# Attention inside a conditioned transformer block: fp32 probabilities as moving operand, and stacking from SBUF to SBUF

### Which function is being tuned?

```python
x = xn * (1.0 + scale) + shift                      # conditioned RMS norm, per core x is 512 x 512
nx = _ada_rmsnorm(x, time_emb, ...)
q = (nx @ wq + bq).reshape(b, s, 16, 32)            # k and v in the same way
q = q * c + _rotate_half(q) * si                    # k in the same way
scores = jnp.einsum('bshd,bthd->bhst', q, k) / jnp.sqrt(32.)
probs = jax.nn.softmax(scores, axis=-1)
attn = jnp.einsum('bhst,bthd->bshd', probs, v).reshape(b, s, 512)
x = x + attn @ wo + bo
nx = _ada_rmsnorm(x, time_emb, ...)
return x + (gelu(nx @ w_gate) * (nx @ w_up)) @ w_down
```

### What was edited?

The product with v is turned round. v stays fp32 and becomes the stationary operand, 64 columns for each head (32 of v and 32 ones, which give the sum of the probabilities in 32 equal rows); the fp32 probabilities move, 512 columns at a time. Two heads are done together, the even one into rows 0 to 63 of one PSUM bank and the odd one into rows 64 to 127, in alternating instructions. The output then lies with features on the partitions, so that it needs no transpose; the sums are turned with VectorE's 32x32 transposes, inverted, turned back and multiplied in once for four heads. The three pairs of PSUM banks become six single banks, so maxima and exponentials work on 512 columns each. Stacking goes from SBUF to SBUF, six DMAs for each of the four groups of q and k, the high half's first.

```diff
@@ sync: stacking @@
-                sp.wait_ge(q_lo, 2 * (n + 1))
-                sp.dma_start(split_dram[n].rearrange("(c p) a s -> p c (a s)", c=2),
-                             qhl[:, n % 2, :, :, :].rearrange("p c a s -> p c (a s)")).then_inc(q_out, 16)
-                sp.wait_ge(q_out, 16 * (n + 1))
-                for block_row, part in enumerate((0, 1, 0) if m == "k" else (0, 0, 1)):
-                    sp.dma_start(dst[block_row * HD:(block_row + 1) * HD, r * HP:(r + 1) * HP, :],
-                                 split_dram[n, :, part, :].rearrange("(d h) s -> d h s", h=HP)).then_inc(stacked, 16)
+                for part, made in ((0, q_hi), (1, q_lo)):
+                    for c in range(2):
+                        sp.wait_ge(made, 2 * n + c + 1)
+                        for block_row, of in enumerate((0, 1, 0) if m == "k" else (0, 0, 1)):
+                            if of != part:
+                                continue
+                            at = block_row * HD + c * (HD // 2)
+                            sp.dma_start(dst[at:at + HD // 2, r * HP:(r + 1) * HP, :], qhl[:, n % 2, c, part, :]).then_inc(stacked[n], 16)
@@ tensor: product with v @@
+def block_probs(b):
+    return [(2 * (b // 2) + c, 2 * (b % 2) + k) for k in range(2) for c in range(2)]
-            def probs_v(h):
-                ps, filled = ring_turn("pv", h)
-                pe.wait_ge(p_lo_first, 2 * h + 2)
-                pe.wait_ge(p_lo_second, 2 * h + 2)
-                for s in range(TT):
-                    for k in range(TT):
-                        for a in range(2):
-                            mm = nc.tensor.matmul(ps[:, s * VW:(s + 1) * VW], probs[:, h % 2, a, k * S + s * P:k * S + (s + 1) * P],
-                                                  v[:, k, h, :], start=(k == 0 and a == 0), stop=(k == TT - 1 and a == 1))
+            def probs_v(b):
+                i = b // 2
...
+                for h, k in block_probs(b):
+                    pe.wait_ge(*bank_read("probs", h, k))
+                for h, k in block_probs(b):
+                    at = 2 * HD * (h % 2)
+                    mm = nc.tensor.matmul(ring[0][at:at + 2 * HD, :], v[:, k, i, HD * (h % 2):HD * (h % 2 + 2)], probs[:, slot(h, k), :], start=(k == 0), stop=(k == TT - 1))
+                mm.then_inc(pv_done, 1)
@@ tensor: loop @@
+            for b in range(H):
...
+                for t, (h, k) in enumerate(block_probs(b)):
+                    scores("probs", h, k)
+                    if b + LEAD < H:
+                        scores("max", b + LEAD, t)
...
+                if b:
+                    probs_v(b - 1)
@@ scalar @@
-                nc.scalar.activation(p32[:, j, :].rearrange("p (k s) -> p k s", k=2), pairs[n][:, :, :], ACT.Exp, scale=1.0 / SQRT_HD).then_inc(exp_done(h, j)[0], 1)
...
-                nc.scalar.activation(probs[:, h % 2, 0, 2 * j * S:(2 * j + tiles) * S].rearrange("p (k s) -> p k s", k=tiles), pairs[n][:, 0:tiles, :],
-                                     ACT.Exp, scale=1.0 / SQRT_HD).then_inc(pair_free[n], 1)
+                nc.scalar.activation(probs[:, slot(h, k), :], bank[n], ACT.Exp, scale=1.0 / SQRT_HD).then_inc(bank_free[n], 1)
+            def copy_pv(i):
+                act.wait_ge(pv_done, 2 * i + 2)
+                for c in range(2):
+                    h = 2 * i + c
+                    at = HD * (h % HT)
+                    nc.scalar.copy(osb[at:at + HD, h // HT, :], ring[0][3 * HD * c:3 * HD * c + HD, :]).then_inc(o_copied, 1)
@@ vector @@
-                nc.vector.tensor_tensor(lo, p32[:, j, 0:S], hi, ALU.subtract).then_inc(p_lo_first, 1)
-                nc.vector.tensor_tensor(osb[:, :, h * HD:(h + 1) * HD], ps[:, :, 0:HD], pvl[:, h % 2, :, :], ALU.add).then_inc(ring_free[k], 1)
+                    nc.vector.transpose(den_turned[at:at + HD, :], ring[0][HD * (c + 1):HD * (c + 2), :]).then_inc(den_turn, 1)
+                nc.vector.reciprocal(rden[:, :], den_turned.rearrange("p (b j) -> p b j", j=HD)[:, :, 0]).then_inc(den_inverse, 1)
+                nc.vector.transpose(den_inv.rearrange("p (b j) -> p b j", j=HD),
+                                    rden[:, :].rearrange("p (b o) -> p b o", o=1).to_broadcast([P, S // HD, HD])).then_inc(den_set, 1)
@@ gpsimd @@
-                nc.gpsimd.tensor_tensor(probs[:, h % 2, 1, keys], p32[:, j, S:2 * S], probs[:, h % 2, 0, keys], ALU.subtract).then_inc(p_lo_second, 1)
+                nc.gpsimd.tensor_tensor(osb[:, g, :], osb[:, g, :], den_inv, ALU.mult).then_inc(o_set, 1)
```

More of the change, by code:

```diff
@@ L30 @@
 SQRT_HD = float(HD) ** 0.5
-LN_SCALE = 8 * 0.6931471805599453
 MAGIC = 12582912.0
-VW = 2 * HD + 1
+SLOTS = 8
+BANKS = 6
 PARTS = [(0, 0), (0, 1), (1, 0)]
@@ L80, in after_step @@
 def after_step(h):
-    uses = [("mt", g) for g in MT_STEP if MT_STEP[g] == h]
-    uses += [("ot", k) for k in range(len(OT_STEP)) if OT_STEP[k] == h]
-    return uses
+    return [("mt", g) for g in MT_STEP if MT_STEP[g] == h]
 AFTER_QK = [("v", 0, 0), ("v", 0, 1), ("t2", 0), ("max", 0, 0), ("max", 0, 1), ("max", 1, 0), ("v", 1, 0), ("max", 1, 1), ("v", 1, 1),
@@ L95 @@
 WO_STEP = {H - 3: [(0, 0), (0, 1)], H - 2: [(1, 0), (1, 1)]}
-OT_STEP = [HT * (g + 1) + 2 for g in range(KT - 1)]
+PV_STEP = {2 * i + 2: i for i in range(H // 2 - 1)}
+OUT_STEP = {HT * (g + 1) + 1: g for g in range(KT - 1)}
 def ring_turns():
@@ L102, in ring_turns @@
     for i, use in enumerate(ring_uses()):
-        k = i % 2 if use[0] == "proj" else 0 if use[0] in ("v", "pv") or use == ("ssq", 0) else 1
+        k = i % 2 if use[0] == "proj" else 0 if use[0] == "v" else 1
         at[use] = (k, count[k])
         count[k] += 1
-    return at
-RING = ring_turns()
+    return at, count
+RING, RING_USES = ring_turns()
 T1_WHOLE = 3
@@ L114, with bank_uses, bank_turns @@
 W_ORDER = [1, 0, 2, 3]
[L115 to L125, removed]
-    return uses
[L129 to L133, removed]
+FOUR_BANKS = H - HT
+def block_probs(b):
+    return [(2 * (b // 2) + c, 2 * (b % 2) + k) for k in range(2) for c in range(2)]
+def bank_uses():
+    uses = [("max", h, t) for h in range(LEAD) for t in range(TT)]
+    for b in range(H):
+        for t, (h, k) in enumerate(block_probs(b)):
+            uses.append(("probs", h, k))
+            if b + LEAD < H:
+                uses.append(("max", b + LEAD, t))
+    return uses
+def bank_turns():
+    uses = bank_uses()
+    n = uses.index(("probs", *block_probs(FOUR_BANKS)[0]))
+    count, at = [0] * BANKS, {}
     for i, use in enumerate(uses):
-        k = i % 3 if i < n else (i - n) % 2
+        k = i % BANKS if i < n else (i - n) % (BANKS - 2)
         at[use] = (k, count[k])
@@ L138, in pair_turns, with slot @@
     return at, count
[L141 to L147, removed]
+BANK, BANK_USES = bank_turns()
+def slot(h, k):
+    b = 2 * (h // 2) + k // 2
+    return (4 * b + block_probs(b).index((h, k))) % SLOTS
 GU = turns([(u, f) for f in range(FT) for u in "gu"], 4)
@@ L267, in ring_read, with bank_read @@
             return ring_free[k], before + 1
[L269 to L274, removed]
+        def bank_read(*use):
+            k, before = BANK[use]
+            return bank_free[k], before + 1
         def vec(name):
@@ L371, in _ @@
             inverse(0)
+            pool.wait_ge(emb_done, 1)
+            nc.gpsimd.memset(v[:, :, :, HD:2 * HD], 1.0).then_inc(memory_set, 1)
             inverse(1)
[L374 to L385, removed]
-                nc.gpsimd.tensor_tensor(probs[:, h % 2, 1, keys], p32[:, j, S:2 * S], probs[:, h % 2, 0, keys], ALU.subtract).then_inc(p_lo_second, 1)
             def negated_maxima(g):
                 heads = slice(g * HT, (g + 1) * HT)
[L391 to L394, removed]
+                pool.wait_ge(*bank_read("max", g * HT + HT - 1, TT - 1))
+                nc.gpsimd.tensor_scalar(nmf[:, :, :], mx[:, heads, :].rearrange("p h t -> p t h"), -1.0, None, ALU.mult).then_inc(nm_step, 1)
                 pool.wait_ge(memory_set, 2)
@@ L399, in negated_maxima, with divide @@
                 nc.gpsimd.tensor_tensor(nm[:, :, heads, 1], nmf[:, :, :], nm[:, :, heads, 0], ALU.subtract).then_inc(nm_set, 1)
+            def divide(g):
+                pool.wait_ge(den_set, g + 1)
+                pool.wait_ge(o_copied, HT * (g + 1))
+                nc.gpsimd.tensor_tensor(osb[:, g, :], osb[:, g, :], den_inv, ALU.mult).then_inc(o_set, 1)
             negated_maxima(0)
[L402 to L414, removed]
+            negated_maxima(1)
+            for g in range(2, KT):
+                negated_maxima(g)
+                divide(g - 2)
+            divide(KT - 2)
             inverse(2)
@@ L511, in project_v, with scores @@
                     mm.then_inc(filled, 1)
-            def scores(kind, h, j):
-                n, before = PAIR[(kind, h, j)]
+            def scores(kind, h, t):
+                n, before = BANK[(kind, h, t)]
                 if before:
[L517 to L524, removed]
+                    pe.wait_ge(bank_free[n], before)
```

(225 more changed lines are left out.)

67 lines of the change are left out of this document (28 added, 39 removed).

### What does the profiler show before the change?

How to read it: one execution, slowest core, us unless ns; L and a number is a source line. 1 busy time by engine, 2 the same in 40 slices (tenths; PEclk the granted TensorE clock), 3 DMA queues, 4 the chain that set the end, 5 groups by cost and what they waited for, 6 DMA issues and landing times.

```text
span 322.5 us, 4662 instructions; the slowest of 8 cores (318.9 to 322.5 us)
## 1 busy us (share of the span) xinstructions
PE 273.8 (85%) x1796; PEld 149.3 (46%) x1796; DVE 203.3 (63%) x296; ACT 151.9 (47%) x213; POOL 62.5 (19%) x71
## 2 busy tenths in 40 slices
PE   0299969996997887675977949999999999999995
PEld 0299824462454553353443724444444444444442
DVE  1186879997899899979994475545352525351113
ACT  1526585534139999967684324424242333331110
POOL 1001100000006676688883020000000000000000
PEclk9999999996999999969889757999999999999999
DMA  7999993376710600047004152250400000000003
GB/s 167 338 330 328 325 322 98 112 182 166 183 28 2 211 3 19 0 139 272 1 2 145 51 197 93 102 196 6 191 2 0 0 0 2 0 0 2 1 0 130
DMA packets 9173, 35.02 MB, mean 109 GB/s; under 512 B 1056, under 2 KB 4768, under 8 KB 7072
## 3 DMA queue, kind: packets, MB, share of 16 engines
q1 hardware_dynamic: 9152, 34.74, 33.6%
HBM read 31.06 MB, written 3.15 MB: 106 GB/s over the span
## 4 chain that ended last, share of the span: by engine, by line
PE 48%; DVE 12%; issue 7%; ACT 5%; POOL 4%; DMA 3%; POOLq 1%; SPq 0%; ACTq 0%; DVEq 0%
PE ring L429 16%; PE pair L429 14%; PE pair L640 12%; DVE mx L1026 3%; POOL probs L386 3%; DVE probs L1081 3%; ACT p L774 3%; PE pair L521 2%; DVE probs L1077 2%; DMA attn_area<-qk_split 2%; PE ring L545 2%; PE pair L563 2%; DMA qk_split<-qhl 2%; ACT probs L781 1%; DVE x2T L1160 1%
## 5 line engine op out<-in xcount | busy, mean ns | idle before, releaser
L386 POOL TENSOR_TENSOR probs<-p,probs 128x512 f16<-128x512 f32 x32 | 44.4, 1390 | 19.7 <-ACT probs L781 14.2
L429 PE MATMUL pair<-nx,attn_area 128*128 128x512 f16 x192 | 45.2, 394 | 2.4 <-DVE nx L980 2.4
L640 PE MATMUL pair<-hT,attn_area 128*128 128x512 f16 x192 | 43.7, 379 | 0.0
L429 PE MATMUL ring<-nx,attn_area 128*128 128x512 f16 x192 | 42.7, 379 | 0.0
L1026 DVE TENSOR_REDUCE mx<-pair 128x2 f32<-128x1024 f32 x32 | 38.3, 1213 | 4.4 <-PE pair L521 4.4
L774 ACT ACTIVATE p<-pair 128x1024 f32<-128x1024 f32 x32 | 33.1, 1034 | 7.6 <-POOL probs L386 4.9
L429 PEld LDWEIGHTS pair<-nx,attn_area 128*128 128x128 f16 x192 | 19.3, 101 | 27.0 <-issue 3.2
L429 PEld LDWEIGHTS ring<-nx,attn_area 128*128 128x128 f16 x192 | 18.8, 98 | 22.6
L640 PEld LDWEIGHTS pair<-hT,attn_area 128*128 128x128 f16 x192 | 18.8, 98 | 22.7
L545 PE MATMUL ring<-v,probs 128*128 128x65 f16 x512 | 19.1, 197 | 11.9 <-POOL probs L386 7.9
L1081 DVE TENSOR_TENSOR probs<-p,probs 128x512 f16<-128x512 f32 x32 | 26.8, 838 | 1.0 <-ACT probs L781 0.4
(11 more groups left out here) (128 smaller groups left out, 369.3 us busy)
## 6 DMA issues: line engine op xcount, KB each, us to landing
mods_w<-in_gud SPq DMA_DIRECT2D x4, 1536.0 KB, 7.3
mods_w<-in_t SPq DMA_DIRECT2D x1, 3072.0 KB, 13.8
attn_area<-qk_split SPq DMA_DIRECT2D x12, 256.0 KB, 4.7
stage<-in_gud SPq DMA_DIRECT2D x2, 1536.0 KB, 6.8
probs<-in_gud SPq DMA_DIRECT2D x2, 1536.0 KB, 7.2
probs<-in_w_proj SPq DMA_DIRECT2D x4, 512.0 KB, 8.5
mods_w<-in_t SPq DMA_DIRECT2D x1, 2048.0 KB, 19.2
attn_area<-in_wqkvo SPq DMA_DIRECT2D x2, 1024.0 KB, 23.1
```

Of the source, the lines that this page charges most:

```text
L386: nc.gpsimd.tensor_tensor(probs[:, h % 2, 1, keys], p32[:, j, S:2 * S], probs[:, h % 2, 0, keys], ALU.subtract).then_inc(p_lo_second, 1)
L429: mm = nc.tensor.matmul(ps, lhs(p, k), rhs(q, k), start=(k == 0 and p + q == 0), stop=(k == KT - 1 and (p, q) == PARTS[-1]))
L640: mm = nc.tensor.matmul(bank[m], wdn[:, f // GF % 4, p, f % GF, m * P:(m + 1) * P], hT[:, q, f % 3, :], start=(f == 0 and p + q == 0), sto ...
```

### What were the times without the change?

| what | value |
|---|---|
| time, median of 2 runs | 330.37 us (330.0 to 330.74) |
| the profiled execution's own time | 324.34 us |
| its span on the slowest core | 322.5 us (cores 318.9 to 322.5) |
| TensorE busy (matmuls) | 273.8 us, 85% |
| VectorE busy | 203.3 us, 63% |
| ScalarE busy | 151.9 us, 47% |
| GpSimd busy | 62.5 us, 19% |
| granted TensorE clock, mean of this core | 0.942 of full speed |
| row maxima on VectorE, 128x1024 each | 38.3 us in 32 instructions, 1,213 ns each |
| exponentials on ScalarE, 128x1024 each, to fp32 | 33.1 us in 32 instructions, 1,034 ns each |
| GpSimd's subtractions, 128x512 each | 44.4 us in 32 instructions, 1,390 ns each |

### What did the forecast say?

The prediction took TensorE to become the loop's limit after the change. Loop 11 us less and stacking 2 us less, with the tail about unchanged, took 330.4 us less 13 to 317.5 us, range 309 to 333.

### Did it help?

Change in run time: -4.4%.

| what | before | after |
|---|---|---|
| time, median | 329.94 us (10 runs) | 314.23 us (11 runs) |
| ratio after / before, 95% interval | | 0.9557 [0.9515, 0.9600] |
| the profiled execution's own time | 324.34 us | 313.99 us |
| its spans: slowest core, median of eight cores | 322.5, 319.5 us | 312.2, 310.3 us |
| first product for the maxima starts (median of cores) | 76.5 us | 73.7 us |

A forecast was written before the change was run, and what follows sets the result against it.

The forecast's parts named there:

- What bounds the loop: Loop over heads: no single engine full before, VectorE full earlier, a ScalarE, VectorE, GpSimd chain in late heads; TensorE limits after.
- The price of the fp32 products: Products with v: 0.85 to 1.03 us per 512 columns; all 64 take 55 to 66 us, or 27 to 33 side by side.
- The strongest way to the slower side: Column halves do not overlap: loop about 88 us instead of 74, kernel about 342 us; slower by over 2% given 0.17.
- The loop's gain: Loop over heads: TensorE work 57 to 63 us, taken as 63 with bank stalls, against 74: 11 us less.
- Stacking: Ahead of the loop: direct stacking drops one of two DMA trips, returning most of TensorE's 3.3 us wait: 2 us.
- The tail: After the last product with v: about as long, as copies, turns and a multiplication replace addition and transposes.
- The sum: Whole kernel: 330.4 us less 13 gives 317.5 us; chance 0.71 of being faster by over 2%.

### Why the prediction held, and where its terms were off

The main cause of the measured 4.4% is that the split of the probabilities into float16 halves is gone from the loop over heads. That it set the pace was tested on the kernel before: with the split and the low half's products left out it took 300.86 us in place of 329, its loop 48.8 us in place of 76.0. The change gives about two thirds of that back to TensorE, whose fp32 products now fill the loop: 67.1 us. What its single banks and the transposes left out add was not taken apart.

- **What bounds the loop.** The prediction had no single engine filling the loop before, but VectorE in the early heads and a chain through ScalarE, VectorE and GpSimd in the late ones, and TensorE as the limit after. The traces show it: on one core VectorE was busy for 9.96 of 10 us in the early heads, and over the whole loop for 70.4 of 75.0 us before and 40.7 of 67.1 us after, while TensorE went from 58.2 to 63.4 us.
- **The price of the fp32 products.** 0.85 to 1.03 us each alone and 27 to 33 us for all 64 with the halves side by side were predicted. Measured: 0.90 us each alone (3.58 us for four) and 1.87 us for four side by side, 30 us for 16 groups. The strongest way to the slower side, halves that do not overlap, was put at 342 us; with both heads forced into one half the kernel took 342.25 us, 4.0% longer than the kernel before. That the two figures agree so closely is luck: that loop took 94.2 us where 88 had been put. But the overlap carries the whole gain. The Trainium skill states such an overlap under "TensorEngine Tiling (Array Packing)", Key Properties, as tiles that load weights and multiply in parallel; the weight loads here agree, in twos with two halves and single with one.
- **The loop's gain was over-sized.** 11 us were predicted (63 us against 74), 8.9 measured (67.1 against 76.0 between comparable marks). The 63 us were the upper end of an estimate of 57 to 63 us of TensorE work, with stalls taken to fit in. The work alone came to 63.4 us (one core's busy time in the loop), and the stalls came on top: TensorE stood idle for 3.7 us, 2.0 of them for ScalarE's copies out of the one bank that all pairs of heads use in turn, and at some steps the chain leaves it for VectorE's turning of the sums.
- **Stacking.** 2 us were predicted. With stacking through DRAM put back, the changed kernel took 315.6 to 315.7 us, against 313.1 to 313.4 for direct stacking on the same chip (measured with the order of the products changed, which made no difference): 2.5 us.
- **The tail was said to stay as long; it grew by 1.8 us.** This is the stretch from the start of the last product with v to the last broadcast of the second norm, 14.9 us before and 16.7 after. Half of the growth is work: on cores whose TensorE kept the full clock up to the second norm's sums of squares and through them it went from 14.9 to 15.9 us, 0.4 for the longer last product and 0.5 for a longer chain, since copies, turns and a multiplication cost that much more than the addition and transposes that they replace. The other 0.8 us is the clock: on five of the eight cores after the change, and on three before, TensorE fell to 1.2 GHz within those sums. TensorE's timeline of core 5, before and then after (start us, us, what):

```profile
169.49 1.15 PE L545 MATMUL ring<-v,probs 128*128 128x65 f16 x32
170.48 1.46 PE L563 MATMUL pair<-nx,wqkvo 128*128 128x512 f16 x6
172.87 0.63 PE L553 MATMUL ring<-ident,osb 128*128 128x128 f32 x4 [0.93 <-POOL osb L413]
...
175.06 2.76 PE L563 MATMUL pair<-nx,wqkvo 128*128 128x512 f16 x12 [0.92 <-DVE nx L1096]
```

```profile
159.06 1.94 PE L532 MATMUL ring<-probs,v 128*64 128x512 f32 x8
160.93 4.06 PE L543 MATMUL pair<-nx,wqkvo 128*128 128x512 f16 x18
165.87 2.76 PE L543 MATMUL pair<-nx,wqkvo 128*128 128x512 f16 x12 [0.87 <-DVE nx L1038]
...
170.17 0.58 PE L596 MATMUL pair<-ones,osb 128*128 128x1 f32 x4
170.62 0.85 PE L596 MATMUL ring<-ones,osb 128*128 128x1 f32 x4
171.33 0.99 PE L596 MATMUL pair<-ones,osb 128*128 128x1 f32 x4
```

  Output products that ran in TensorE's gaps before now stand behind the last product: 18 in 4.06 us, where six in 1.46 us were left. They did not lengthen the stretch, as TensorE had done them 0.87 us before VectorE released the last twelve. Four products of the sums took 0.58 us at a granted clock of 1.00 (168.5 to 170.7 us) and 0.99 us at 0.50 (170.8 to 173.2 us).
- **The sum.** 13 us were predicted (330.4 less 13 is 317.4, put as 317.5), 9.2 us lie between the median cores of the two profiles, and 14.5 us by the ratio of the times. That the forecast of 317.5 us is close to 314.23 is in part luck: a term that it lacked made up for the loop's gain and the tail, which were put too well by 2.1 and 1.8 us. That term is the slowest core of the kernel before. In the profile that the prediction was made from it exceeded the median core by 3.0 us, of which 2.5 lie behind the loop. In another profile one core with half-speed stretches in the early heads had a span of 326.2 us where most others had 320 to 322. The changed kernel kept the full clock through its loop on all eight cores of its profile (granted clock 1.00 from 95 to 165 us), and its ten executions vary from 312.4 to 314.8 us. Ten idle products in each late step of the kernel before made no difference that can be told (327.44 us, ratio 0.9969), so the late heads are not where most of this is lost. In that run the loop took 75.4 to 75.5 us on cores with no half-clock time in the early heads, and 77.2 to 80.3 us on cores with 6.8 to 13.7 us of it. The early heads are thus the likely place of most of it; no run isolated them.

### What carries over to other kernels?

Precision that is bought with splitting is paid for on the elementwise engines; moving it to an engine with slack pays only as far as that engine's own price leaves room, so price both sides (here 27 us of loop removed, 18 given back). Independent small fp32 products belong in different column halves: the same eight passes took 1.87 or 3.58 us. When an engine's gaps close, what used to run in them moves to the end of the stage; look whether it ends last there (here it did not, by 0.87 us).

### What was not expected of the hardware?

- Which order the products are written in made no difference: with both products of the even head ahead of those of the odd one the group still took 1.87 us with the weight loads in twos, although two passes in the same half start 0.43 us apart. The two loads that come together must then belong to different heads, which the written order holds apart. The Trainium skill, "TensorE: Matmul & The Clock Gate", The mechanism, has products start strictly in program order; the trace here does not agree with that for different halves, and it does not show what pairs them.
- A TensorE at half clock is not always a loss. A stretch of 13.7 us at 1.2 GHz in the early heads went with a loop 4.9 us longer (80.3 against 75.4 us) than that of a neighbour in the same execution, while cores of the kernel before with 3.4 to 13.7 us at half clock in the late heads alone had loops of 74.7 to 76.5 us.
- Direct stacking is not quick by itself: its 128 KB DMAs took 7.0 us from issue to landing, against 4.7 us for 256 KB from DRAM. But the chain before had two trips one after the other (4.86 and 5.52 us for the last group that the first maxima need), and after it has one (7.51 us).
